# Rebuilding the head of a layer-norm and sign-weight kernel: batch 0 among the weight blocks, the shift summed on VectorE

## The chip, the cores and the metric

The kernel runs on one core of a Trainium2 chip. The metric is the device time of one execution in microseconds (us); for the kernel before, the median of three runs is 1201.01 us (1199.47 to 1201.83). One further execution was profiled: its own time is 1200.54 us, and the span of its instructions is 1198.8 us.

## The reference

There are 128 batches, each x[b] a matrix of 128 channels by 1024 time steps in float32. For each batch:

```
h   = einsum('ct,cd->dt', x[b], cond_w[subject[b]]) + bias[subject[b]]    # C = D = 128, T = 1024, 8 subjects
xn  = (h - mean(h)) * rsqrt(var(h) + 1e-5) * ln_w + ln_b                  # mean and var over the 1024
y   = xn @ sign(weight).T                                                 # 1024 x 1024
out[b] = x[b] + y * max(abs(weight)) * gamma + beta
```

Three things don't depend on the batch: the gain `max|weight| * gamma`, the transposed signs of `weight`, and the shift `(sign(weight) @ ln_b) * max|weight| * gamma + beta`, a row of 1024 that is added to every row of every output.

## The kernel before, in words

All engines run programs written out by hand and joined by semaphores; nothing is planned. The 1024 columns are K = 8 blocks of 128. The mean is taken off x ahead of the projection (`centre`, ScalarE: a sum with an accumulator, a scale by -1/T, and x minus the mean into `xc`), and the bias is kept without its own mean.

The steady loop has one window per batch. In window i TensorE runs `project(i + 1)` (8 float32 matmuls, `xc` blocks by the subject's matrix, into `h_ps`) and `large_product(i)` (32 matmuls of 128x512: 8 blocks, a high and a low part `hi` and `lo`, two halves, into `big_ps`). VectorE runs, in this order: `scale_product(i - 1)` (product times inverse deviation times gain), `take_h(i + 1)` (adds the bias), `add_x(i - 1)` (writes `ys`), `variance(i)`, `shift_x(i + 1)` (adds the shift to x in place), `low_part(i + 1)`, and `sum_partitions(i + 1)` (the squares, turned and grouped). ScalarE runs `centre(i + 2)`, then `scale_and_square(i + 1)`: `hw` = h times `ln_w` in eight pieces, `hi` = `hw` rounded, and the squares. GpSimd makes the inverse deviation with one `pow` on 128 numbers. SyncE issues all the DMAs of the loop: `store(b)`, `load(b + 4)` into one of four buffers of x, and `regroup_squares(b + 2)`, a small trip through DRAM (one put, a wait, four gets) that brings the partition sums of squares to the rows that need them. The engines take their instructions in order; one that waits holds all behind it.

The head, ahead of the loop: SyncE loads the eight weight blocks (512 KB each), x 0, the subjects' matrices, the bias broadcast to 128 partitions, x 1, gamma, beta, x 2 and x 3 (L180 to L190). ScalarE's own queue loads `ln_b` and `ln_w` as columns, 1024 pieces of four bytes each (L214 to L218). ScalarE takes the signs of block j, TensorE turns them (L339), VectorE copies them to `signT` (`keep`, L433). The shift is a large product of its own: `ln_b` is spread to `hw[:, 1]` (L437), split into `hi` and `lo`, and multiplied as batch -1 (L345), with `project(0)` inside it; VectorE turns its result into `out_shift` (L483, L487). The product of batch 0 comes after it. `max|weight|` is taken block by block on VectorE (L444) and across partitions on GpSimd (L548). Because of batch -1, the counts that the loop waits for are one higher than the batch (`big_done`, `hi_done`, `lo_done`, `hw_done`, `big_read`).

```
            pe.wait_ge(kept, K)
            pe.wait_ge(subj_id_loaded, 16)
            pe.wait_ge(subj_w_loaded, 16)
            large_product(-1, 1, False, with_projection_of_0=True)
```

## Time and profile before

| | |
|---|---|
| median of 3 runs | 1201.01 us (1199.47 to 1201.83) |
| the profiled execution's own time | 1200.54 us |
| its span | 1198.8 us |
| TensorE busy | 1179.8 us (98%), 6240 instructions |
| VectorE busy | 970.8 us (81%), 1051 instructions |
| ScalarE busy | 901.7 us (75%), 1802 instructions |
| GpSimd busy | 186.2 us (16%), 137 instructions |
| DMA | 141.22 MB, mean 118 GB/s |

The page calls TensorE's matmuls PE and its weight loads PEld, VectorE DVE, ScalarE ACT, GpSimd POOL and SyncE SP; a q behind a name is its sequencer issuing a DMA. Busy shares are averages over the span. Ends of matmuls are modelled, so times are best read from start to start.

### The profile page before, as it was taken

How to read it: one execution, taken by the hardware profiler on the slowest of the kernel's cores; microseconds unless marked ns; L12 is line 12 of the kernel's file. 1: busy time of each engine (PE TensorE's matmuls, PEld its weight loads, DVE VectorE, ACT ScalarE, POOL GpSimd, SP SyncE). 2: the span in 40 equal slices, each digit the busy share in tenths (PEclk: the TensorE clock that was granted, in tenths of full speed). 3: DMA queues.
4: the chain of work that ended last, by engine and by line, in shares of the span. 5: the costliest groups of instructions: out<-in, count | busy, mean ns of one | idle time of the engine just before them, and what ended most of it. 6: DMA issues, size and time to landing. Idle time of an engine off the chain costs nothing.

```text
span 1198.8 us, 21279 instructions
## 1 busy us (share of the span) xinstructions
PE 1179.8 (98%) x6240; PEld 1011.7 (84%) x6241; DVE 970.8 (81%) x1051; ACT 901.7 (75%) x1802; POOL 186.2 (16%) x137
## 2 busy tenths in 40 slices
PE   5999999999999999999999999999999999999998
PEld 4888888888888888888888888888888888888886
DVE  7888888878888878878878888887887888888786
ACT  6677877777777777777777777777777777777773
POOL 0011111111111111111111111111111111111111
PEclk8999999999999999999999999999999999999999
DMA  7143343343343333334334334333333433433342
GB/s 281 47 131 106 114 132 105 116 130 105 105 137 109 105 123 123 105 120 126 105 105 139 107 105 131 115 106 121 125 105 110 129 113 105 134 112 105 118 128 70
DMA packets 133884, 141.22 MB, mean 118 GB/s; under 512 B 98545, under 2 KB 99570, under 8 KB 133874
## 3 DMA queue, kind: packets, MB, share of 16 engines
q1 hardware_dynamic: 131792, 141.09, 37.6%
q10 hardware_dynamic: 2082, 0.01, 0.1%
q8 instruction: 5, 0.08, 0.0%
q14 instruction: 5, 0.04, 0.0%
HBM read 73.67 MB, written 67.37 MB: 118 GB/s over the span
## 4 chain that ended last, share of the span: by engine, by line
issue 95%; PE 1%; DVE 1%; DMA 1%; POOL 1%; POOLq 1%; ACT 0%; SPq 0%; DVEq 0%
POOL rstd L558 1%; PE big_ps L317 1%; DMA w_rows<-in_L_ffn_weight 1%; DVE signT L433 0%; PE h_ps L296 0%; POOLq L563 0%; POOLq L555 0%; ACT w_sign L261 0%; DMA sq_own<-sq_dram 0%; DVE scaled L531 0%; DMA sq_dram<-sq_group 0%; DVE ys L535 0%; DVE h L393 0%; SPq L177 0%; DVE lo L409 0%
## 5 line engine op out<-in xcount | busy, mean ns | idle before, releaser
L317 PE MATMUL big_ps<-signT,hi 128*128 128x512 f32 x2064 | 650.4, 396 | 4.6 <-DVE signT L433 2.5
L317 PE MATMUL big_ps<-signT,lo 128*128 128x512 f32 x2064 | 639.1, 390 | 0.0
L317 PEld LDWEIGHTS big_ps<-signT,lo 128*128 128x128 f32 x2064 | 387.7, 188 | 82.6
L317 PEld LDWEIGHTS big_ps<-signT,hi 128*128 128x128 f32 x2064 | 378.6, 188 | 78.2 <-issue 3.0
L247 ACT ACTIVATE hw<-h,lnw_t 128x128 f32<-128x128 f32 x1024 | 313.9, 389 | 75.9 <-DVE h L393 75.3
L558 POOL TENSOR_TENSOR rstd<-var_eps,neg_half 128x1 f32<-128x1 f32 x128 | 185.1, 1446 | 972.7 <-DVE var_eps L428 964.4
L224 ACT ACTIVATE x_copy<-xs 128x1024 f32<-128x1024 f32 x128 | 135.4, 1058 | 187.3 <-DMA xs<-in_x 187.3
L296 PEld LDWEIGHTS h_ps<-subj_w,xc 128*128 128x128 f32 x2048 | 250.0, 193 | 9.9
L296 PE MATMUL h_ps<-subj_w,xc 128*128 x2048 | 250.7, 276 | 0.0
L409 DVE TENSOR_TENSOR lo<-hw,hi 128x1024 fp32r<-128x1024 f32 x129 | 157.8, 1224 | 30.6 <-ACT hi L239 28.9
L373 DVE SCALAR_TENSOR_TENSOR scaled<-big_ps,rstd,out_gain 128x1024 f32<-128x1024 f32 x127 | 162.2, 1277 | 12.3 <-issue 10.6
L393 DVE TENSOR_TENSOR h<-h_ps,bias_dev 128x1024 f32<-128x1024 f32 x128 | 156.2, 1221 | 17.9 <-PE h_ps L296 17.1
L415 DVE TRANSPOSE_TENSOR_REDUCE sq_turn<-sq 128x32 f32<-128x1024 f32 x128 | 158.4, 1238 | 0.0
L401 DVE TENSOR_TENSOR xs<-xs,out_shift 128x1024 f32<-128x1024 f32 x128 | 155.5, 1216 | 0.0
L382 DVE TENSOR_TENSOR ys<-scaled,xs 128x1024 f32<-128x1024 f32 x127 | 154.5, 1216 | 0.0
L232 ACT ACTIVATE xc<-xs,x_mean_neg 128x1024 f32<-128x1024 f32 x128 | 147.5, 1153 | 6.5
L239 ACT ACTIVATE hi<-hw 128x1024 fp32r<-128x1024 f32 x129 | 137.1, 1062 | 4.1
L428 DVE TENSOR_REDUCE var_eps<-sq_own 128x1 f32<-128x5 f32 x128 | 20.2, 158 | 141.0 <-DMA sq_own<-sq_dram 141.0
L255 ACT ACTIVATE sq<-h 128x1024 f32<-128x1024 f32 x128 | 133.7, 1044 | 0.0
L420 DVE TENSOR_REDUCE sq_group<-sq_turn 128x4 f32<-128x32 f32 x128 | 27.0, 211 | 15.5
L227 ACT ACTIVATE x_mean_neg<-x_sum 128x1 f32<-128x1 f32 x128 | 26.0, 203 | 4.0
L224 ACT ACTIVATION_READ_ACCUMULATOR x_copy<-xs 128x1 f32 x128 | 23.8, 186 | 0.0
(26 smaller groups left out, 51.5 us busy)
## 6 DMA issues: line engine op xcount, KB each, us to landing
xs<-in_x SPq DMA_DIRECT2D x128, 512.0 KB, 3.9
out<-ys SPq DMA_DIRECT2D x127, 512.0 KB, 2.9
sq_own<-sq_dram SPq DMA_DIRECT2D x512, 0.5 KB, 2.0
w_rows<-in_L_ffn_weight SPq DMA_DIRECT2D x8, 512.0 KB, 8.1
sq_dram<-sq_group SPq DMA_DIRECT2D x128, 2.0 KB, 1.4
subj_w<-in_L_cond_weights SPq DMA_DIRECT2D x1, 512.0 KB, 12.8
bias_dev<-in_fside_8xS SPq DMA_DIRECT2D x1, 512.0 KB, 13.6
out_gain<-in_L_ffn_gamma SPq DMA_DIRECT2D x1, 512.0 KB, 8.7
```

Source lines behind the costliest of these rows:

```text
L224: nc.scalar.activation(x_copy[:], xs[:, u % UNROLL, :], ACT.Copy, accum_out=x_sum[:, par:par + 1]).then_inc(summed, 1)
L232: nc.scalar.activation(xc[:, par, :], xs[:, u % UNROLL, :], ACT.Identity, bias=x_mean_neg[:, par:par + 1]).then_inc(centred, 1)
L247: last = nc.scalar.activation(hw[:, par, k * P:(k + 1) * P], h[:, par, k * P:(k + 1) * P], ACT.Copy, scale=lnw_t[:, k:k + 1])
L296: last = nc.tensor.matmul(h_ps[:, k * P:(k + 1) * P], xc[:, par, k * P:(k + 1) * P], subj_w[:, bass.ds(s, 1), :].rearrange("c a d -> c (a ...
L317: return nc.tensor.matmul(big_ps[:, par, o:o + HALF], part[:, par, k * P:(k + 1) * P], signT[:, k, o:o + HALF], start=(k == 0 and part is hi),
L373: nc.vector.scalar_tensor_tensor(scaled[:], big_ps[:, par, :], rstd[:, par:par + 1], out_gain[:], ALU.mult, ALU.mult).then_inc(big_read, 1)
L382: nc.vector.tensor_tensor(ys[:, u % 2, :], scaled[:], xs[:, u % UNROLL, :], ALU.add)\
L393: nc.vector.tensor_tensor(h[:, par, :].rearrange("p (k d) -> p k d", k=K), h_ps[:].rearrange("p (k d) -> p k d", k=K), bias_dev[:, bass.ds ...
L401: nc.vector.tensor_tensor(xs[:, u % UNROLL, :], xs[:, u % UNROLL, :], out_shift[:], ALU.add).then_inc(shifted, 1)
L409: nc.vector.tensor_tensor(lo[:, par, :], hw[:, par, :], hi[:, par, :].bitcast(f32), ALU.subtract).then_inc(lo_done, 1)
L415: nc.vector.tensor_reduce(sq_turn[:], sq[:].rearrange("p (n d) -> p n d", d=Q), AX.X, ALU.add, apply_transpose=True).then_inc(sq_turned, 1)
L558: nc.gpsimd.tensor_tensor(rstd[:, par:par + 1], var_eps[:], neg_half[:], ALU.pow).then_inc(rstd_done, 1)
```

## The change

The product of batch -1 is gone. The kernel now does this instead:

- Batch 0 goes in between the weight blocks: x 0 and the subjects' matrices are loaded third and fourth, `centre(0)` stands behind sign 1, `project(0)` behind turn 1, and `hi` 0 behind sign 6. GpSimd makes `hw` 0 and `lo` 0. The first large product runs half by half, and its first half doesn't wait for the last blocks; `project(1)` stands within it.
- The bias comes as one row of 4 KB on ScalarE's queue and is spread over the partitions by two float32 matmuls with a row of ones.
- `max|weight|` over the partitions goes through DRAM: 128 rows of 16 bytes are written, and all of them are read back to every partition and reduced on VectorE; the reduction on GpSimd is gone.
- The dots of `ln_b` with each row of signs are eight `scalar_tensor_tensor` with an accumulator on VectorE, two behind each of the windows 2 to 5. They are turned in 32x32 blocks, written to DRAM in rows of 128 bytes, and read back as `out_shift`; two passes ahead of window 7 finish it.
- `shift_x` starts with batch 8 (`LATE`). The outputs of batches 0 to 7 are stored without the shift, and GpSimd adds it to them in DRAM with eight accumulating DMAs of 512 KB, one behind each inverse deviation of 11 to 18.
- All waits of the loop count from the batch itself. `scale_product(0)` and `add_x(0)` now stand ahead of window 2.

The diff, cut to its core:

```diff
-    for j in range(K):
+    def load_weights(j):
         sp.dma_start(w_rows[:, j, :], weight[j * P:(j + 1) * P, :]).then_inc(w_loaded[j], 16)
+
+    load_weights(0)
+    load_weights(1)
     load(0, 0)
     sp.dma_start(subj_w[:], cond_w.rearrange("s c d -> c s d")).then_inc(subj_w_loaded, 16)
-    sp.dma_start(bias_dev[:], bias.rearrange("s d -> (s d)").partition_broadcast(P)
-                 .rearrange("p (s d) -> p s d", s=S)).then_inc(bias_loaded, 16)
+    for j in range(2, K):
+        load_weights(j)
     load(1, 1)
     sp.dma_start(out_gain[:], gamma.partition_broadcast(P)).then_inc(gamma_loaded, 16)
-    sp.dma_start(out_shift[:], beta.partition_broadcast(P)).then_inc(beta_loaded, 16)
-    for b in range(2, UNROLL):
-        load(b, b)
+    load(2, 2)
+    load(3, 3)
+    sp.wait_ge(w_max_step, 1)
+    sp.wait_ge(signed, 1)
+    sp.dma_start(lnb_row, ln_b.partition_broadcast(P)).then_inc(lnb_loaded, 16)
+    sp.wait_ge(w_max_step, 3)
+    sp.wait_ge(signed, 3)
+    sp.dma_start(beta_row, beta.partition_broadcast(P)).then_inc(beta_loaded, 16)
     sp.wait_ge(eps_made, 1)
     regroup_squares(0, first=True)
+
+    sp.wait_ge(w_max_step, K + 1)
+    sp.dma_start(w_max_dram.rearrange("(p a) -> p a", p=P), w_max_pairs[:]).then_inc(w_max_put, 16)
+    sp.wait_ge(w_max_put, 16)
+    sp.wait_ge(signed, 4)
+    sp.dma_start(w_max_rows, w_max_dram.partition_broadcast(P)).then_inc(w_max_got, 16)
     regroup_squares(1)
 
-    with sp.Fori(0, B // UNROLL - 1) as g:
+    def turn_around(b, slot):
+        store(b, slot % 2)
+        load(b + UNROLL, slot)
+        regroup_squares(b + 2)
+
+    for b in range(LATE):
+        turn_around(b, b % UNROLL)
+        if b == 4:
+            sp.wait_ge(lnb_step, K + 1)
+            for q in range(NQ):
+                sp.dma_start(lnb_dram[:, q, :], lnb_turn[q * Q:q * Q + K, :]).then_inc(lnb_put, 16)
+            sp.wait_ge(lnb_put, 16 * NQ)
+            sp.dma_start(out_shift[:], lnb_dram.rearrange("k q d -> (k q d)").partition_broadcast(P))                      .then_inc(lnb_got, 16)
+    with sp.Fori(LATE // UNROLL, B // UNROLL - 1) as g:
         for u in range(UNROLL):
-            store(UNROLL * g + u, u % 2)
-            load(UNROLL * g + (u + UNROLL), u)
...
-    act.dma_start(lnb_t[:], ln_b.rearrange("(k p) -> p k", p=P), allow_slow_non_contiguous=True)\
-       .then_inc(lnb_loaded, 16)
+    act.dma_start(bias_row, bias.rearrange("(a s) d -> a (s d)", a=1)).then_inc(bias_loaded, 16)
...
+    sign(0)
+    sign(1)
     centre(0, 0, 1, False)
+    for j in range(2, 7):
+        sign(j)
+    high_part(0, 0, False)
+    sign(7)
     centre(1, 1, 1, False)
-    act.wait_ge(lnw_loaded, 16)
-    scale_and_square(0, 0, False, first=True)
+    square(0, 0, first=True)
...
+    def first_large_product():
+
+        pe.wait_ge(hi_done, 1)
+        pe.wait_ge(lo_done, 1)
+        for o in (0, HALF):
+            pe.wait_ge(kept, 5 if o == 0 else K)
+            for k in range(K):
+                for part in (hi, lo):
+                    last = product_step(0, k, part, o)
+                if o == 0 and k == 3:
+                    project(1, 1)
...
+    pe.wait_ge(one_made, 1)
+    pe.wait_ge(bias_loaded, 16)
+    for o in (0, HALF):
+        last = nc.tensor.matmul(h_ps[:, o:o + HALF], one_row, bias_row[:, o:o + HALF],
+                                start=True, stop=True)
+    last.then_inc(bias_spread, 1)
+    turn(0)
+    turn(1)
+    pe.wait_ge(bias_step, 2)
     pe.wait_ge(subj_id_loaded, 16)
     pe.wait_ge(subj_w_loaded, 16)
-    large_product(-1, 1, False, with_projection_of_0=True)
+    project(0, 0, first=True)
+    for j in range(2, K):
+        turn(j)
+    first_large_product()
...
+    nc.vector.memset(one_row, 1.0).then_inc(one_made, 1)
+    nc.vector.memset(lnb_dot[:], 0.0).then_inc(lnb_cleared, 1)
     block_max(0)
+    dve.wait_ge(bias_spread, 1)
+    nc.vector.tensor_scalar(h[:, 1, :], h_ps[:], float(T), 1.0 / T, ALU.mult, ALU.mult)              .then_inc(bias_step, 1)
     dve.wait_ge(bias_step, 1)
+    nc.vector.tensor_tensor(bias_dev[:].rearrange("p s d -> p (s d)"), h_ps[:], h[:, 1, :],
                             ALU.subtract).then_inc(bias_step, 1)
     dve.wait_ge(bias_step, 2)
+    keep(0)
+    keep(1)
+    block_max(1)
     dve.wait_ge(subj_id_loaded, 16)
+    take_h(0, 0, False)
+    for j in range(2, K):
+        keep(j)
     block_max(2)
     block_max(3)
     sum_partitions(0, first=True)
+    block_max(4)
+    take_h(1, 1, False)
+    block_max(5)
+    block_max(6)
     block_max(7)
     dve.wait_ge(w_max_step, K)
+    nc.vector.tensor_reduce(w_max_pairs[:], w_max[:].rearrange("p (a b) -> p a b", b=2),
+                            AX.X, ALU.max).then_inc(w_max_step, 1)
+    low_part(1, 1, False)
+    sum_partitions(1)
     variance(0, first=True)
+
+    def make_gain():
+
+        dve.wait_ge(w_max_got, 16)
+        nc.vector.tensor_reduce(w_max_all[:], w_max_rows, AX.X, ALU.max).then_inc(w_max_done, 1)
+        dve.wait_ge(gamma_loaded, 16)
+        dve.wait_ge(w_max_done, 1)
+        nc.vector.tensor_scalar(out_gain[:], out_gain[:], w_max_all[:, 0:1], None, ALU.mult)\
+          .then_inc(gain_done, 1)
+        dve.wait_ge(gain_done, 1)
+
+    def dot_with_lnb(j):
+
+        dve.wait_ge(signed, K)
+        dve.wait_ge(lnb_loaded, 16)
+        dve.wait_ge(lnb_cleared, 1)
+        if j:
+            dve.wait_ge(lnb_step, j)
+        nc.vector.scalar_tensor_tensor(lnb_signed, w_sign[:, j, :], 1.0, lnb_row,
+                                       ALU.mult, ALU.mult, accum_out=lnb_dot[:, j:j + 1])\
+          .then_inc(lnb_step, 1)
+
+    def turn_dots():
+
+        dve.wait_ge(lnb_step, K)
+        nc.vector.transpose(lnb_turn[:], lnb_dot[:]).then_inc(lnb_step, 1)
+
+    def make_shift():
+
+        dve.wait_ge(lnb_got, 16)
+        nc.vector.tensor_tensor(out_shift[:], out_shift[:], out_gain[:], ALU.mult)                  .then_inc(shift_step, 1)
+        dve.wait_ge(shift_step, 1)
+        dve.wait_ge(beta_loaded, 16)
+        nc.vector.tensor_tensor(out_shift[:], out_shift[:], beta_row, ALU.add)                  .then_inc(shift_step, 1)
+        dve.wait_ge(shift_step, 2)
+
+    take_h(2, 2, True)
+    make_gain()
+    scale_product(0, 0)
+    add_x(0, 0, None, False)
+    variance(1)
+    low_part(2, 0, True)
+    sum_partitions(2)
+
...
+    for i in range(2, LATE + 1):
+        if i == LATE - 1:
+            make_shift()
+        window(i, i, (i - 1) // 2 if i >= 3 else None, False, i + 1 >= LATE)
+        if i <= 5:
+            dot_with_lnb(2 * i - 4)
+            dot_with_lnb(2 * i - 3)
+        if i == 5:
+            turn_dots()
...
+    pool.wait_ge(lnw_loaded, 16)
+    pool.wait_ge(h_done, 1)
+    nc.gpsimd.tensor_tensor(hw[:, 0, :].rearrange("p (k d) -> p k d", k=K),
+                            h[:, 0, :].rearrange("p (k d) -> p k d", k=K),
+                            lnw_t[:].rearrange("p (k a) -> p k a", a=1).broadcast_to([P, K, P]),
+                            ALU.mult).then_inc(hw_done, 1)
+    pool.wait_ge(hi_done, 1)
+    pool.wait_ge(hw_done, 1)
+    nc.gpsimd.tensor_tensor(lo[:, 0, :], hw[:, 0, :], hi[:, 0, :].bitcast(f32), ALU.subtract)\
...
+    def shift_late(b):
+
+        pool.wait_ge(shift_step, 2)
+        pool.wait_ge(y_stored[b % 2], 16 * (b // 2 + 1))
+        pool.dma_start(out[b, :, :], out_shift[:], accum_op=ALU.add).then_inc(late_shifted, 16)
+
+    for b in range(2 * LATE + 4):
+        inverse_deviation(b, b % 2, b >= 2)
+        if LATE + 3 <= b < 2 * LATE + 3:
+            shift_late(b - (LATE + 3))
```

## Rows read from the trace of the kernel before

**Rows 1.** The page: the span, busy us by engine, TensorE's granted clock in slices.

```profile
span 1198.8 us, 21279 instructions
...
PE 1179.8 (98%) x6240; PEld 1011.7 (84%) x6241; DVE 970.8 (81%) x1051; ACT 901.7 (75%) x1802; POOL 186.2 (16%) x137
...
PEclk8999999999999999999999999999999999999999
```

**Rows 2.** Stretches: start:end, length, busy us, granted clock, DMA share, GB/s.

```profile
0.00:19.50 19.50, 7.34 (x65) 5.54 (x66) 13.24 (x13) 12.96 (x14) 0.71 (x7) 0.97 0.93 315
19.50:24.60 5.10, 5.10 (x20) 4.71 (x21) 4.26 (x4) 2.50 (x4) 0.00 (x0) 0.50 1.03 410
...
117.20:1193.80 1076.60, 1076.33 (x5683) 923.81 (x5681) 875.55 (x950) 819.60 (x1648) 172.82 (x119) 1.00 0.37 115
```

**Rows 3.** Timeline, TensorE, head: start, us, then what, [idle before <- releaser].

```profile
16.40 0.62 PE L339 MATMUL big_ps<-ident,w_sign 128*128 128x128 bf16 x8 [0.76 <-ACT w_sign L261]
...
19.50 1.22 PE L317 MATMUL big_ps<-signT,hi 128*128 128x512 f32 x2 [2.47 <-DVE signT L433]
...
21.37 3.62 PE L296 MATMUL h_ps<-subj_w,xc 128*128 x16
...
33.00 0.71 PE L317 MATMUL big_ps<-signT,hi 128*128 128x512 f32 x2
```

**Rows 4.** Timeline, TensorE, batch 2's product, projection 10, batch 9's product.

```profile
52.85 0.70 PE L317 MATMUL big_ps<-signT,hi 128*128 128x512 f32 x2 [1.47 <-issue]
...
115.53 1.95 PE L296 MATMUL h_ps<-subj_w,xc 128*128 x16
117.23 0.71 PE L317 MATMUL big_ps<-signT,hi 128*128 128x512 f32 x2
...
124.60 0.61 PE L296 MATMUL h_ps<-subj_w,xc 128*128 x4
```

**Rows 5.** Timeline of ScalarE's head, and one line of the DMA issues.

```profile
8.48 1.06 ACT L261 ACTIVATE w_sign<-w_rows 128x1024 bf16<-128x1024 f32 x1 [0.29 <-DMA w_rows<-in_L_ffn_weight]
...
16.71 1.06 ACT L224 ACTIVATE x_copy<-xs 128x1024 f32<-128x1024 f32 x1 [0.36 <-DMA xs<-in_x]
...
18.13 1.15 ACT L232 ACTIVATE xc<-xs,x_mean_neg 128x1024 f32<-128x1024 f32 x1
...
lnw_t<-in_L_ffn_ln_weight ACTq DMA_DIRECT2D x1, 4.0 KB, 15.0
```

**Rows 6.** Timeline, VectorE, head.

```profile
14.83 4.61 DVE L433 CAST signT<-big_ps 128x1024 fp32r<-128x1024 bf16 x4
...
21.76 2.35 DVE L444 TENSOR_REDUCE w_max<-w_rows 128x1 f32<-128x1024 f32 x2
...
35.62 0.75 DVE L478 TENSOR_SCALAR out_gain<-out_gain,w_max_all 128x1024 f32<-128x1024 f32 x1 [0.62 <-POOL w_max_all L548]
```

**Rows 7.** Timeline, VectorE and ScalarE, one steady window.

```profile
118.13 1.28 DVE L373 SCALAR_TENSOR_TENSOR scaled<-big_ps,rstd,out_gain 128x1024 f32<-128x1024 f32 x1
119.32 1.22 DVE L393 TENSOR_TENSOR h<-h_ps,bias_dev 128x1024 f32<-128x1024 f32 x1
...
122.92 0.16 DVE L428 TENSOR_REDUCE var_eps<-sq_own 128x1 f32<-128x5 f32 x1 [1.25 <-DMA sq_own<-sq_dram]
122.99 1.22 DVE L401 TENSOR_TENSOR xs<-xs,out_shift 128x1024 f32<-128x1024 f32 x1
124.15 1.23 DVE L409 TENSOR_TENSOR lo<-hw,hi 128x1024 fp32r<-128x1024 f32 x1
125.29 1.24 DVE L415 TRANSPOSE_TENSOR_REDUCE sq_turn<-sq 128x32 f32<-128x1024 f32 x1
...
126.78 1.28 DVE L373 SCALAR_TENSOR_TENSOR scaled<-big_ps,rstd,out_gain 128x1024 f32<-128x1024 f32 x1
...
120.57 2.45 ACT L247 ACTIVATE hw<-h,lnw_t 128x128 f32<-128x128 f32 x8 [0.30 <-DVE h L393]
123.05 1.06 ACT L239 ACTIVATE hi<-hw 128x1024 fp32r<-128x1024 f32 x1
```

**Rows 8.** Who waited, in total and longest; DMA issues, KB, us to landing.

```profile
ACT x_copy L224 <- DMA xs<-in_x: 187.3, 126, 3.6
...
xs<-in_x SPq DMA_DIRECT2D x128, 512.0 KB, 3.9
```

More of the change, by code:

```diff
@@ L98, in adaln_ffn @@
         var_eps = sb("var_eps", [P, 1])
+        lnb_dot = sb("lnb_dot", [P, Q])
+        lnb_turn = sb("lnb_turn", [P, Q])
+        lnb_row = w_rows[:, 0, :]
+        lnb_signed = w_rows[:, 1, :]
+        beta_row = w_rows[:, 2, :]
+        w_max_rows = w_rows[:, 3, 0:P * K // 2]
+        bias_row = ys[0:1, 0, :]
+        one_row = ys[0:1, 1, 0:P]
+        w_max_dram = nc.dram_tensor("w_max_dram", (P * K // 2,), f32).ap()
+        lnb_dram = nc.dram_tensor("lnb_dram", (K, NQ, Q), f32).ap()
         sq_dram = nc.dram_tensor("sq_dram", (NQ, Q, NQ), f32).ap()
@@ L310, in large_product @@
                             last = product_step(par, k, part, o)
-                    if k == 0 and with_projection_of_0:
-                        project(0, 0, first=True)
+                last.then_inc(big_done, 1)
+            def first_large_product():
[8 more added lines that the diff above has]
+                            project(1, 1)
                 last.then_inc(big_done, 1)
@@ L333, in _, with turn @@
             pe.wait_ge(const_made, 3)
-            for j in range(K):
+            def turn(j):
                 pe.wait_ge(signed, j + 1)
@@ L445, in block_max @@
                                         apply_absolute_value=True).then_inc(w_max_step, 1)
+            nc.vector.memset(one_row, 1.0).then_inc(one_made, 1)
+            nc.vector.memset(lnb_dot[:], 0.0).then_inc(lnb_cleared, 1)
             block_max(0)
-            block_max(1)
-            for j in range(K):
-                keep(j)
-                if j == 3:
-                    low_part(-1, 1, False)
-            dve.wait_ge(bias_loaded, 16)
-            nc.vector.tensor_scalar(h[:, 1, :], bias_dev[:].rearrange("p s d -> p (s d)"), float(T),
-                                    1.0 / T, ALU.mult, ALU.mult).then_inc(bias_step, 1)
+            dve.wait_ge(bias_spread, 1)
@@ L482, in _ @@
-            dve.wait_ge(big_done, 1)
-            nc.vector.tensor_tensor(scaled[:], big_ps[:, 1, :], out_gain[:], ALU.mult)\
-              .then_inc(big_read, 1)
-            dve.wait_ge(big_read, 1)
-            dve.wait_ge(beta_loaded, 16)
-            nc.vector.tensor_tensor(out_shift[:], scaled[:], out_shift[:], ALU.add)\
-              .then_inc(shift_step, 1)
-            variance(0, first=True)
-            low_part(1, 1, True)
-            sum_partitions(1)
-            dve.wait_ge(shift_step, 1)
@@ L496, in window @@
+            make_gain()
[4 more added lines that the diff above has]
+            sum_partitions(2)
+            def window(i, u, stores, late, shift):
                 scale_product(i - 1, u - 1)
                 take_h(i + 1, u + 1, True)
-                if not steady and i == 1:
-                    shift_x(0, 0)
-                    shift_x(1, 1)
-                add_x(i - 1, u - 1, stores)
+                add_x(i - 1, u - 1, stores, late)
@@ L502, in window @@
                 variance(i)
-                shift_x(i + 1, u + 1)
+                if shift:
+                    shift_x(i + 1, u + 1)
                 low_part(i + 1, (u + 1) % 2, True)
                 sum_partitions(i + 1)
-            for i in range(1, UNROLL):
-                window(i, i, (i - 1) // 2 if i >= 3 else None, False)
-            with dve.Fori(1, B // UNROLL - 1) as g:
-                for u in range(UNROLL):
-                    window(UNROLL * g + u, u, (UNROLL // 2) * g + (u - 1) // 2, True)
@@ L513, in _ @@
-            for u in range(UNROLL):
-                i = B - UNROLL + u
-                scale_product(i - 1, u - 1)
+            for i in range(2, LATE + 1):
[7 more added lines that the diff above has]
+                    turn_dots()
+            with dve.Fori(LATE // UNROLL, B // UNROLL - 1) as g:
+                for u in range(1, UNROLL + 1):
+                    window(UNROLL * g + u, u, (UNROLL // 2) * g + (u - 1) // 2, True, True)
@@ L516, in _ @@
+            for i in range(B - UNROLL + 1, B):
+                scale_product(i - 1, i - 1)
                 if i + 1 < B:
-                    take_h(i + 1, u + 1, True)
-                add_x(i - 1, u - 1, (i - 1) // 2)
+                    take_h(i + 1, i + 1, True)
+                add_x(i - 1, i - 1, (i - 1) // 2, True)
                 variance(i)
                 if i + 1 < B:
-                    shift_x(i + 1, u + 1)
-                    low_part(i + 1, (u + 1) % 2, True)
+                    shift_x(i + 1, i + 1)
+                    low_part(i + 1, (i + 1) % 2, True)
```

108 lines of the change are left out of this document (49 added, 59 removed).

## The prediction

> **What bounds the kernel now.** I read the page's engine shares first: TensorE is busy 1179.8 of 1198.8 us at a granted clock of 0.9 to full [rows 1]. Then the stretches: from 117.2 us to 1193.8 us TensorE is busy 1076.33 of 1076.60 us [rows 2], so the steady loop can give nothing and the change leaves its matmuls alone. One batch there costs 1.70 us of projection (115.53 to 117.23) and 7.37 us of large product, 9.07 together [rows 4]. So the question is one number: when does the large product of batch 9 start? Before, that is at 117.23 us [rows 4]; every microsecond it moves moves the end, as long as nothing later stalls. Last I read the timeline of the head and of one steady window of VectorE, because after the change VectorE has to keep that loop fed while it does new work.
>
> **What the old head costs.** The shift product starts at 19.50 us, 2.5 us after the last transposes (16.40 + 0.62) ended, and finds TensorE at the lower level: the granted clock is 0.50 in 19.5 to 24.6, and projection 0 takes 3.62 us instead of 1.95. The large product of batch 0 starts at 33.00 us [rows 2 to 4]. One more cost shows at 52.85 us, where the product of batch 2 begins after 1.47 us of idling [rows 4]: VectorE is late with `lo`. That lateness is the second thing to be followed.
>
> **The new head, step by step.** Loads: the eight weight blocks and x 0 land some 1.4 us apart (block 2 is used at 8.48, x 0, the ninth, at 16.71 [rows 5]). x 0 is now third, so it lands near 8.0 (between 7.0 and 8.5, as the 1024 four-byte pieces of `lnb_t` are gone). Centring it takes from 16.71 to 19.28 in the trace, 2.6 us [rows 5], so it ends near 10.8. The bias row on TensorE is two f32 matmuls of 512 columns; eight projections of 128 columns took 3.62 us at the low level [rows 3], so these 1024 columns cost about 3.6 us, from 3 to 6.6 us, ahead of the transposes. VectorE turns them into `bias_dev` in two passes of 1.2 us, by 9.2. Both lie beside the wait for x 0; the cover is 1.6 us. Projection 0 at the low level ends near 14.6, `take_h(0)` (1.22) near 15.9. `lnw_t` landed 15.0 us after its issue [rows 5]; it is issued at about the same time now, but with less ahead of it, so I let it land by 16. GpSimd then makes hw 0. No row shows a GpSimd pass of 128x1024. From below it is VectorE's 1.22 us, from above I allow three times that, 3.7; I take 2.45, what ScalarE needs for the same multiplication [rows 7]. That gives hw at 18.4, hi at 19.5 (1.06), lo from GpSimd at 22.0. Sign 7 stands behind hi 0 on ScalarE, so block 7 is signed at 20.5, turned at 21.4, and kept (4.61 us for four, 1.2 each [rows 6]) at 22.8. The large product of batch 0 starts at 22.0, 11.0 us earlier than 33.00. The Trainium skill (GPSIMD Engine Reference, section 3.1) has 4497 ns for 2048 f32 elements of `tensor_tensor`; by that both passes would be near 2.25 us and this start 0.4 us earlier.
>
> The clock: 2.5 us of idling went with the fall before. Now the gap is from turn 6 (about 18.2) to turn 7 (20.6), 2.4 us, so I assume the low level again for the first 5.1 us of the product, as in the trace, a cost of 2.5 us of TensorE time, and nothing if it doesn't fall.
>
> **VectorE's chain to window 2.** Call D(w) the start of `scale_product(w-1)`. After keep 7 at 22.8 stand: maxima 2 and 3 (2.35 for two [rows 6]) 25.15; `sum_partitions(0)` (1.49, from 125.29 to 126.78 [rows 7]) 26.65; maximum 4, 27.8; `take_h(1)` 29.0; maxima 5 to 7, 32.5; the pairs 32.7; lo 1, 33.95; sum 1, 35.4; variance 0 and `take_h(2)` 36.8. The maximum goes to DRAM and back meanwhile (two transfers of 1.5 to 2.5 us from 32.7: 37). `make_gain` is a reduction of 512 columns (0.65) and the 0.75 of [rows 6], 38.4; scale 0, add 0 and variance 1 to 41.0; lo 2, 42.2; sum 2, 43.7. So D(2) = 43.7, while the products of batches 1 and 2 start at 35.6 and 44.7. TensorE is some 8 us ahead of the old kernel here, and so is VectorE.
>
> **What the dots take back.** A steady window of VectorE repeats after 8.65 us (118.13 to 126.78) [rows 7]. Its chain is: scale, take_h ends 2.4 us after D, ScalarE makes hw (2.45) and hi (1.06), lo then starts 6.0 after D, and ends 7.25 after D; turn and sum end it at 8.65. Removing `shift_x` (1.22) gives nothing, since lo waits for hi anyway: variance at +4.8 plus the shift reach +6.0, and hi comes at the same time. Two dots after the sum do lengthen it, for nothing runs under them that the next window needs. Each is one `scalar_tensor_tensor` with an accumulator. The nearest row is the scale's, 1.28 us [rows 7]; from below 0.75, `tensor_scalar` on the same columns [rows 6], from above double, 2.5. I take 1.28, so 2.55 for a pair, and a window of 11.2 against TensorE's 9.07. TensorE stalls on `lo` once D(w) is more than 10.8 - 7.25 = 3.5 us behind the end of product w-1.
>
> Window by window: x 4 is loaded only after y 0 (41), lands 3.9 us later [rows 8], is centred by 47.9, so ScalarE starts hw 3 late, lo 3 starts at 51.5, and D(3) = 51.5 + 2.6 + 2.55 = 56.6. D(4) = 67.8, D(5) = 79.0, D(6) = 90.3 with the 32-column transpose. D(7) = 98.95; `make_shift` puts two dependent passes of 1.25 us ahead of its scale, so lo 8 ends at 98.95 + 2.5 + 7.3 = 108.75, the product of batch 8 starts at 108.85 and that of batch 9 at 117.9. SyncE holds the four small puts, the wait and the broadcast of `out_shift` behind window 5; store 5 and load 9 go out 1.7 us late, which an 11.2 us window covers. Result: 117.9 against 117.23, plus 0.7 us. Of the 9 us won at the start all is given back: TensorE alone would have been at 44.7 + 7 x 9.07 = 108.2.
>
> **The late shift.** Eight accumulating DMAs of 512 KB from GpSimd's queue join windows 11 to 18. ScalarE's wait for x is already 187.3 us in 126 times [rows 8], so x is not early; but it is hidden. The engines ran at 410 GB/s when full [rows 2], so 512 KB more is 1.3 us of transfer per window if it meets the x load and none if not. An x that is 1.3 us late enters every second window, so up to 0.65 each, 5.2 in all, less what VectorE gained since window 9 (0.42 per window). Bounds 0 and 5; I take 0.5, as the wait reached 3.6 us without TensorE stalling after 117 us. It also occupies GpSimd beside the inverse deviation, which has 7 us of room in a window.
>
> The sum: span 1198.8 + 0.7 + 0.5 = 1200.0, and 1.74 around it (1200.54 - 1198.8), 1201.7 us; the median of three before is 1201.0.
>
> **Rivals.** (a) VectorE arrives at window 2 earlier and the dots cost less than a scale: x 0 at 7.0, a GpSimd pass at 1.3 and no wait for the maximum bring D(2) to about 41, dots of 1.1 take another 1.4 off. That is 3 to 4 us less, 1198. For it: all these terms lie inside their bounds; against: only if most go one way. (b) The lead is kept: the dots hide (ScalarE's chain shorter, or a perf mode giving 0.75 a dot), TensorE is the bound at 108.2, 1192. Against it: nothing in [rows 7] lets lo start before +6.0. (c) The dots run at half rate. They are the only instructions here with an accumulator and two SBUF sources; at 2.45 each the eight cost 9.4 us more, from the third pair on undiluted: 1211. The place is windows 2 to 5 and it decides as soon as a dot is over 1.5 us. The Trainium skill (Vector Engine (DVE) Microarchitecture Reference, section 7) says such an instruction with two non-bf16 SBUF sources halves its throughput; here `w_sign` is bf16 and `lnb_row` is not, so it should not apply, and no row of this trace has such a pair. (d) The accumulating DMAs push x and the squares' round trip behind VectorE's room, at 0.65 a window: 1206. For it: the load-to-landing of x is the last wait of ScalarE in nearly every window; against: DMA is busy only 0.37 of the time [rows 2].
>
> **Chances.** Forecast 0.34, (a) 0.26, (b) 0.10, (c) 0.10, (d) 0.20. Range 1194 to 1208: it holds the forecast, (a) and (d), and leaves out (b) and (c) at 0.2. Its own range for the likeliest is 1199 to 1204. A change below 0.2% (2.4 us) can't be told from none: faster than that takes (b), most of (a) and a little of the forecast, 0.36; slower takes (c), (d) and a little, 0.33; the rest 0.31.
>
> **What would show it.** The start of the product of batch 0 (22.0), D(2) (43.7), a dot's duration (1.28), the period in windows 3 to 5 (11.2, with TensorE idle about 2 us ahead of each product), the start of the product of batch 9 (117.9), and a share of TensorE under 99.9% between 140 and 210 us if (d) holds. I am wrong if the windows with dots are no longer than 9.1 us, or if TensorE idles after batch 9.

## The result, and the profile after

The changed kernel takes 1218.1 us (median of 4, 1217.7 to 1218.9) against 1200.9 for the kernel before, measured beside it: ratio 1.0145, interval 1.0127 to 1.0162. The forecast was 1201.7 with a range up to 1208, so the change is slower by 1.45% where no difference was the likeliest, and outside the range. The profiled execution has a span of 1215.9 us and a time of 1217.7.

The page of the kernel after, lines that answer to [rows 1]:

```profile
span 1215.9 us, 21182 instructions
...
PE 1181.6 (97%) x6212; PEld 1010.7 (83%) x6213; DVE 964.7 (79%) x1060; ACT 898.3 (74%) x1793; POOL 188.1 (15%) x146
```

TensorE's busy time is 2 us more than before and the span 17.1 us longer: nearly all of the loss is idling. Where it idles is found by listing the starts of the projections, which should follow each other after 9.07 us once the kernel is steady. TensorE's timeline after, projection 10 and the product of batch 9 behind it, as in [rows 4]; the product of batch 0 heads the list:

```profile
22.11 0.77 PE L378 MATMUL big_ps<-signT,hi 128*128 128x512 f32 x1 [0.77 <-issue]
...
118.65 1.95 PE L346 MATMUL h_ps<-subj_w,xc 128*128 x16
120.41 0.69 PE L378 MATMUL big_ps<-signT,hi 128*128 128x512 f32 x2
```

The product of batch 0 starts 10.9 us earlier than before. The product of batch 9 starts at 120.41 against 117.23: by then the whole gain is gone and 3.2 us more. Projections 11 to 14 follow at 9.1 us. Then projection 15 is late, and each up to the 22nd, where eight accumulating DMAs run: from projection 14 (155.00) to 22 (241.67) it takes 86.67 us where eight batches of 9.07 are 72.6, so 14.1 us are lost. 3.2 and 14.1 make the 17.1 us to within 0.2. The stretches of after, in the columns of [rows 2]:

```profile
145.93:241.67 95.74, 85.27 (x433) 71.88 (x432) 65.80 (x73) 62.28 (x127) 19.55 (x18) 0.98 0.59 142
241.67:1211.00 969.33, 969.33 (x5121) 832.25 (x5119) 784.07 (x856) 736.59 (x1481) 151.58 (x108) 1.00 0.37 115
```

In the middle stretch TensorE stands still for 10.5 us, and the granted clock is 0.98, since it falls to the lower level (1.2 GHz) after some of these stops: that is the rest of the 14.1 (85.27 us busy where nine batches at full clock take 81.7). The last two columns say what is unusual. The DMA share goes from 0.37 to 0.59 while the bytes go only from 115 to 142 GB/s. So the transfers there hold the engines longer than their bytes need.

One window of that stretch, after, the rows of SyncE's and GpSimd's queues and of whoever waits for them:

```profile
209.93 0.87 POOL L674 DMA_DIRECT2D out<-out_shift  x1
...
211.98 1.06 ACT L268 ACTIVATE x_copy<-xs 128x1024 f32<-128x1024 f32 x1 [3.24 <-DMA xs<-in_x]
...
212.18 0.32 SPq L191 DMA_DIRECT2D sq_dram<-sq_group  x1
...
217.30 1.74 SPq L197 DMA_DIRECT2D sq_own<-sq_dram  x4
```

and the same trip of the squares in two windows of the kernel before:

```profile
118.24 0.32 SPq L171 DMA_DIRECT2D sq_dram<-sq_group  x1
...
119.64 1.74 SPq L177 DMA_DIRECT2D sq_own<-sq_dram  x4
...
144.21 0.32 SPq L171 DMA_DIRECT2D sq_dram<-sq_group  x1
...
146.13 1.74 SPq L177 DMA_DIRECT2D sq_own<-sq_dram  x4
```

SyncE issues the gets (`sq_own`) when the put (`sq_dram`, 2 KB) has landed. Before, that is 1.40 us after the put's issue in three windows of four, and 1.8 to 3.1 us in nearly every fourth (1.92 in the one of 144.21), in the changed kernel too; why it is every fourth stays open. Beside an accumulating DMA it is 2.9 to 5.1 us; here 5.12.

What the put waits for stands in the trace as well. The DMAs issued from 209 to 213 us, with the time from issue to landing, and a stretch shortly before the put lands, in the columns of [rows 2]:

```profile
out<-out_shift POOLq DMA_DIRECT2D x1, 512.0 KB, 7.2
sq_dram<-sq_group SPq DMA_DIRECT2D x1, 2.0 KB, 5.1
...
214.90:217.20 2.30, 2.30 (x10) 1.85 (x9) 1.44 (x2) 1.96 (x7) 0.00 (x0) 0.88 0.00 0
```

The accumulating DMA, issued at 209.93, lands at 217.1; the put, issued at 212.18, at 217.3, although the DMA engines have moved nothing since 214.9 (DMA share 0.00). In all eight windows the put lands 0.2 to 0.4 us behind the accumulating DMA, and in the 24 such windows of e2, e4 and e7 below it lands 0.15 to 0.8 us behind. So the put pays for the time until the accumulating DMA has landed (5.0 to 7.2 us from its issue), which is longer than the time for which that DMA keeps the engines busy.

The put then holds everything. The chain of work that ended last runs through it in each of these windows, and through nothing of TensorE; two pieces of it:

```profile
212.18 5.10 DMA sq_dram<-sq_group
...
224.25 4.31 DMA sq_dram<-sq_group
```

Between the two stand the gets, the variance, `shift_x`, `lo` and the sum of the squares, which ends in the next put. This circle takes 12.07 us here, where TensorE needs 9.07, and with a put of 1.40 us it would take 8.4 (an estimate: 12.07 less 3.7). The store and the next load stand behind the gets on SyncE's queue, so x comes late too, though the load itself lands 4.0 us after its issue, as before (3.9). One reason why it meets the put every time: `shift_late(b)` follows `inverse_deviation` on GpSimd, which follows the variance, which waits for the trip itself. Whatever delays the trip delays the next accumulating DMA by as much, and the two stay together for eight windows. The waits of the engines from 136 to 240 us (in total, times, longest), after:

```profile
ACT x_copy L268 <- DMA xs<-in_x: 24.5, 10, 4.2
DVE var_eps L505 <- DMA sq_own<-sq_dram: 23.3, 9, 4.0
```

and before:

```profile
ACT x_copy L224 <- DMA xs<-in_x: 15.3, 11, 1.8
...
DVE var_eps L428 <- DMA sq_own<-sq_dram: 11.9, 12, 1.3
```

A window has 9.07 us and VectorE's chain in it 8.65 [rows 7], so a wait whose longest grows from 1.3 to 4.0 us can't be covered for long. On the page, two lines price the accumulating DMA: the queue's 2.2% of a span of 1215.9 us is 26.7 us of all 16 engines, 3.3 us for each of the eight, and each lands 5.9 us after its issue:

```profile
q0 software_dynamic: 1152, 4.19, 2.2%
...
out<-out_shift POOLq DMA_DIRECT2D x8, 512.0 KB, 5.9
```

The Trainium skill (DMA: Bandwidth & Descriptors, Issuing engines are not separate DMA queues) states that transfers issued from different engines run on the same 16 DMA engines. The trace agrees, by the put's 1.40 against 5.12 us. Another section of that page (Queues, rings and completion order) says that a DMA engine drains a whole packet of one queue, typically 9 to 17 descriptors, before it switches to another. What the page of the profile counts as packets are single transfers, 144 to one of these DMAs, nine on each of the 16 engines; if those nine are one packet in that sense, a put waits for all of them. The trace agrees: in the windows with an accumulating DMA the put's first bytes move 2.0 to 2.3 us after its issue, about when the accumulation's transfers end, and 0.8 us after it in the kernel before. What is left of the delay, up to 2 us in the window shown, lies between the put's last bytes and its landing.

The head. VectorE's timeline after, from the wait for the maximum on; `DVE L447` is `scale_product`, `L568` a dot:

```profile
39.24 0.69 DVE L554 TENSOR_REDUCE w_max_all<-w_rows 128x1 f32<-128x512 f32 x1 [1.18 <-DMA w_rows<-w_max_dram]
...
59.02 1.28 DVE L447 SCALAR_TENSOR_TENSOR scaled<-big_ps,rstd,out_gain 128x1024 f32<-128x1024 f32 x1
...
65.04 1.23 DVE L486 TENSOR_TENSOR lo<-hw,hi 128x1024 fp32r<-128x1024 f32 x1 [2.40 <-ACT hi L284]
...
67.63 1.22 DVE L568 SCALAR_TENSOR_TENSOR w_rows<-w_sign,w_rows 128x1024 f32<-128x1024 bf16 x1
68.78 0.08 DVE L568 DVE_READ_ACCUMULATOR w_rows<-w_sign,w_rows 128x1 f32 x1
69.00 1.23 DVE L568 SCALAR_TENSOR_TENSOR w_rows<-w_sign,w_rows 128x1024 f32<-128x1024 bf16 x1
...
70.15 1.28 DVE L447 SCALAR_TENSOR_TENSOR scaled<-big_ps,rstd,out_gain 128x1024 f32<-128x1024 f32 x1
```

A window with a pair of dots lasts 70.15 - 59.02 = 11.13 us. Note the 2.40 us that VectorE stands idle ahead of `lo`: one dot with its read (1.30) fits into it with 1.1 us to spare, two (2.6) don't, and here the pair stands behind the sum, where nothing is waited for.

### The profile page after: what moved, and what is told of

It reads as the page before. It is cut to its first block, busy times and chain, and to the rows that moved or that the text cites. A ratio compares the mean times of both kernels' runs of the same rounds, so it can differ in the third digit from the quotient of the medians.

```text
span 1215.9 us, 21182 instructions
## 1 busy us (share of the span) xinstructions
PE 1181.6 (97%) x6212; PEld 1010.7 (83%) x6213; DVE 964.7 (79%) x1060; ACT 898.3 (74%) x1793; POOL 188.1 (15%) x146
## 4 chain that ended last, share of the span: by engine, by line
PE 79%; DVE 8%; DMA 7%; ACT 2%; issue 2%; SPq 2%; DVEq 0%; POOL 0%; POOLq 0%; ACTq 0%
PE big_ps L378 63%; PE h_ps L346 16%; DMA sq_dram<-sq_group 3%; DMA sq_own<-sq_dram 2%; DVE sq_turn L492 2%; DVE lo L486 2%; SPq L197 1%; DVE xs L476 1%; ACT hw L299 1%; DMA xs<-in_x 1%; DVE h L468 1%; ACT hi L284 1%; DVE scaled L447 0%; DMA w_rows<-w_max_dram 0%; DVE w_max L516 0%
## 5 line engine op out<-in xcount | busy, mean ns | idle before, releaser
L667 POOL TENSOR_TENSOR rstd<-var_eps,neg_half 128x1 f32<-128x1 f32 x128 | 176.3, 1377 | 1005.4 <-DVE var_eps L505 1005.4
L447 DVE SCALAR_TENSOR_TENSOR scaled<-big_ps,rstd,out_gain 128x1024 f32<-128x1024 f32 x127 | 162.3, 1278 | 8.0 <-issue 7.8
L486 DVE TENSOR_TENSOR lo<-hw,hi 128x1024 fp32r<-128x1024 f32 x127 | 155.2, 1222 | 16.8 <-ACT hi L284 15.1
L476 DVE TENSOR_TENSOR xs<-xs,out_shift 128x1024 f32<-128x1024 f32 x120 | 145.9, 1215 | 0.0
```

The lines of the kernel that those rows point to most:

```text
L447: nc.vector.scalar_tensor_tensor(scaled[:], big_ps[:, par, :], rstd[:, par:par + 1], out_gain[:], ALU.mult, ALU.mult).then_inc(big_read, 1)
L476: nc.vector.tensor_tensor(xs[:, u % UNROLL, :], xs[:, u % UNROLL, :], out_shift[:], ALU.add).then_inc(shifted, 1)
L486: nc.vector.tensor_tensor(lo[:, par, :], hw[:, par, :], hi[:, par, :].bitcast(f32), ALU.subtract).then_inc(lo_done, 1)
L667: nc.gpsimd.tensor_tensor(rstd[:, par:par + 1], var_eps[:], neg_half[:], ALU.pow).then_inc(rstd_done, 1)
```

## The experiments

Two theories stood at the start for the 14.1 us: the accumulating DMAs by themselves, or VectorE's lateness (caused by the dots) that makes them bite. VectorE's lateness is told below by how long after the start of the same window's projection on TensorE, that is, after the end of the product that it takes up, `scale_product` starts; 0.5 us is the least that occurs, and TensorE stops when it comes to more than some 3.5. For the head: the dots' 2.5 us a window, or a later D(2). Ratios are against the kernel before on the same chip; three chips were used, on which it takes 1202.9 (e1 to e4), 1210.0 (e5 to e8) and 1199.4 us (e9 to e12).

**e1: the late shift left out.** In `inverse_deviation`'s loop on GpSimd:

```diff
-                if LATE + 3 <= b < 2 * LATE + 3:
-                    shift_late(b - (LATE + 3))
```

> The changed kernel without its eight accumulating DMAs (outputs 0 to 7 lack the shift; nothing else is left out). In the trace of the changed kernel the intervals between projections 14 to 22 are 9.81 to 12.97 us instead of 9.07, 14.1 us in all. Theory A, the accumulating DMAs cause them: 1218.1 - 14.1 = 1204.0. Rival B, VectorE is too late after the dots and would have stalled there anyway: no change, 1216 to 1218.

Measured 1204.2 us, ratio 1.0011 [1.0000, 1.0022]. The 14 us are gone and TensorE has no stop after projection 12. The head is as late as in the changed kernel (projection 10 at 117.93 against 118.65).

**e2: the dots left out**, the accumulating DMAs kept. The two waits for the dots' count are changed to match.

```diff
-                if i <= 5:
-                    dot_with_lnb(2 * i - 4)
-                    dot_with_lnb(2 * i - 3)
```

> The changed kernel without its eight dots (the shift is then computed from zeros, so it lacks the ln_b term; DMAs, both shift passes and the late shift stay). Theory A, VectorE's chain of 11.1 us in windows 2 to 5 against 9.07 costs the whole lead of the head: the product of batch 9 starts near 109 to 111 instead of 120.35, about 10 us less, 1208; the accumulating DMAs still cost up to 14. Rival, the chain is bound by x 4 and the trip for the squares whatever the dots do: 1214 or more.

Measured 1217.0 us, 1.0108 [1.0092, 1.0125]: a miss. Eight dots of 1.3 us are gone, yet projection 10 comes at 115.17, only 3.5 us earlier than in the changed kernel, and the accumulating DMAs cost no less than with the dots: from projection 14 (151.46) to 22 (240.53) 16.5 us are lost.

**e3: neither.** Both edits above.

> The changed kernel without the eight accumulating DMAs and without the eight dots (outputs 0 to 7 lack the shift, and the shift of the others lacks its ln_b term). If the two costs are separate and the head alone is what it looks like in the trace (the third projection after the start at 42.98 against 49.44, and 2.6 us of stalls less): 1201 - 9 + 1 = 1193. If the two costs overlap, the sum of what e1 and e2 win is larger than what this wins.

Measured 1200.5 us, 0.9977 [0.9964, 0.9989]: a miss too, by 7 us. TensorE stops without any dot, ahead of projections 9 and 10 (11.54 and 12.17 us apart). What is late there, in the timeline of e3:

```profile
91.65 0.35 SPq L241 DMA_DIRECT2D out_shift<-lnb_dram  x1
...
92.52 0.43 SPq L180 DMA_DIRECT2D xs<-in_x  x1
...
93.97 0.32 SPq L191 DMA_DIRECT2D sq_dram<-sq_group  x1
...
96.16 1.22 DVE L580 TENSOR_TENSOR out_shift<-out_shift,out_gain 128x1024 f32<-128x1024 f32 x1 [2.22 <-DMA out_shift<-lnb_dram]
...
100.17 1.06 ACT L268 ACTIVATE x_copy<-xs 128x1024 f32<-128x1024 f32 x1 [7.94 <-DMA xs<-in_x]
...
100.33 1.76 SPq L197 DMA_DIRECT2D sq_own<-sq_dram  x4
...
102.88 3.68 PE L346 MATMUL h_ps<-subj_w,xc 128*128 x16 [2.30 <-ACT xc L276]
```

The broadcast of `out_shift` into 128 partitions, x 9 and the squares' put meet: the put holds the gets back 6.4 us, ScalarE waits 7.94 us for x, and projection 9 finds TensorE at the lower clock level (3.68 us). None of these transfers accumulates, and yet the put lands only at 100.3, 0.2 us behind the x load that was issued before it. The changed kernel has the same meeting, milder (x 9 lands 6.5 us after its issue, the put takes 2.9), in windows that are over 11 us long anyway. Where the dots go, SyncE's trip of the shift takes their place; so e2 and e3 understate the dots. Between e2 and e3, on one chip, the accumulating DMAs are worth 16.5 us with no dot in either.

**e4: one accumulating DMA in every eighth window**, so that VectorE could catch up between them. `shift_late(n)` then follows window 11 + 8n.

> The changed kernel with the same eight accumulating DMAs, but one in eight windows instead of one in every window. Theory A, each DMA delays VectorE by 1.5 to 3 us through the small put that waits behind it, and VectorE then gains 0.42 us a window: seven quiet windows hide one delay of up to 3 us, so 1204 to 1206, near e1. Rival C, each DMA takes TensorE's time at once, through memory or a shared port, and nothing is made good: 1216 to 1218.

Measured 1217.0 us, 1.0111 [1.0090, 1.0133]: a miss. The windows that are too long sum to some 14 us, as in a row; the longest takes 12.81 us. That window, in the timeline of e4:

```profile
219.33 0.89 POOL L674 DMA_DIRECT2D out<-out_shift  x1
...
221.62 0.32 SPq L191 DMA_DIRECT2D sq_dram<-sq_group  x1
...
226.23 1.75 SPq L197 DMA_DIRECT2D sq_own<-sq_dram  x4
```

The put needs 4.61 us, as in the changed kernel, and the `scale_product` of that window starts 2.57 us behind TensorE's projection, though 0.42 us gained a window over eight should have brought it down to 0.5. The windows between gain up to 0.4 us each where the put lands in 1.40; in every fourth it takes longer (2.57 at 185.3), and VectorE falls back by about what the other three gained. The theory of the lateness isn't empty, though: the DMAs at 293.3 and 367.1 us meet VectorE 0.5 and 1.4 us late and cost TensorE nothing, while the six that meet it 2.2 to 2.6 us late cost 1.0 to 3.7 us each. The delay comes from the DMA, and how much of it reaches TensorE depends on VectorE's room.

**e5: the same bytes in four times as many DMAs.** One quarter (256 columns, 128 KB) in each of the windows 11 to 42.

```diff
-                pool.dma_start(out[b, :, :], out_shift[:], accum_op=ALU.add).then_inc(late_shifted, 16)
+                pool.dma_start(out[b, :, 256 * q:256 * (q + 1)], out_shift[:, 256 * q:256 * (q + 1)], accum_op=ALU.add).then_inc(late_shifted, 16)
```

> The changed kernel, all of it, with each accumulating DMA cut into four of 256 columns, one behind each of 32 inverse deviations (11 to 42) instead of one whole one behind each of 8. The same bytes. Theory D: an accumulating DMA of 512 KB occupies the 16 DMA engines for some 3.3 us (q0: 2.2% of the span for eight) and holds the small put of the squares, 1.4 us when alone, to 2.9 to 5.1 us; a quarter holds it by under 1 us, which VectorE's room takes: 1204 to 1206. Rival E, what costs is a fixed price of each DMA of GpSimd's queue (issue, descriptors, port) whatever its size: 32 of them cost more than 8, 1218 or more.

Measured 1211.8 us, 1.0014 [1.0002, 1.0025], all the work done. The squares' trip in e5, beside a quarter:

```profile
159.44 0.32 SPq L191 DMA_DIRECT2D sq_dram<-sq_group  x1
...
160.84 1.74 SPq L197 DMA_DIRECT2D sq_own<-sq_dram  x4
```

Back at 1.40 us, and so it is in 22 of the 32 windows; the other ten, 1.9 to 3.1 us, are of the kind that the kernel before has as well. A quarter lands some 0.5 us before the put would anyway. The page of e5 has the queue's time:

```profile
q0 software_dynamic: 4608, 4.20, 3.1%
...
out<-out_shift POOLq DMA_DIRECT2D x32, 128.0 KB, 3.1
```

3.1% of 1210.2 us over 32 are 1.17 us for a quarter, 4.7 us for 512 KB, more than the 3.3 of the whole one. So it is not the sum of DMA time that costs, but whether the one DMA ahead of the put lands before the put would.

**e6: the same 512 KB as a plain copy** into a scratch tensor, on the same queue in the same windows.

> The changed kernel with the eight accumulating DMAs turned into plain copies of out_shift to a DRAM buffer of its own, same queue, size and place (outputs 0 to 7 lack the shift). If the bytes and the place are what costs, 1216 to 1218. If it is the accumulation, which keeps the engines 3.3 us for 512 KB against some 1.3 us for a plain load, a put is held by 1 us at most: 1204 to 1208.

Measured 1213.5 us, 1.0023 [1.0014, 1.0033]. The page of e6:

```profile
q0 software_dynamic: 1152, 4.19, 0.9%
...
scratch<-out_shift POOLq DMA_DIRECT2D x8, 512.0 KB, 2.9
```

The plain copy holds the engines 1.4 us and lands after 2.9, the accumulating one 3.3 and 5.9. The bytes and the packets are the same, so the price is the accumulation's. With it e5 fits: DMAs that land after 3.1 and 2.9 us are hidden, one that lands after 5.9 isn't.

**e7: the kernel before with eight accumulating DMAs** after windows 11 to 18 and nothing else.

> The kernel before with eight accumulating DMAs of 512 KB from GpSimd's queue behind inverse deviations 11 to 18 and nothing else changed (they add a block of the weights to outputs 0 to 7). If they cost by themselves what they cost in the changed kernel: 1201 + 14 = 1215. If it takes the lateness of VectorE that the dots left behind: 1201 to 1205.

Measured 1232.3 us, 1.0185 [1.0168, 1.0202]. The old kernel, without any dot, loses 22 us to them, 18.7 of it from projection 14 to 22. So the cost needs neither the dots nor the changed head. Whether it needs a late VectorE is another question: on this chip VectorE is 3.1 us late at the first of these DMAs even in the old kernel, where the trace of the kernel before, from another execution, has 1.8, falling to 0.5 six windows on. What these DMAs cost an old kernel with that much room wasn't run.

**e8 and e9: the dots moved under the wait for `hi`**, one per window between `add_x` and `variance` (the first ahead of `make_gain`, where VectorE waits for the maximum), the two passes of `make_shift` in windows 10 and 11, the shift's trip through DRAM on GpSimd's queue instead of SyncE's, `LATE` = 12, and quarters. The core of the edit on VectorE:

```diff
+            DOTS = {2: [1], 3: [2], 4: [3], 5: [4], 6: [5], 7: [6], 8: [7]}
             take_h(2, 2, True)
+            dot_with_lnb(0)
             make_gain()
...
                 add_x(i - 1, u - 1, stores, late)
+                if isinstance(i, int):
+                    for j in DOTS.get(i, ()):
+                        dot_with_lnb(j)
...
                 variance(i)
```

> The changed kernel with the same work, placed otherwise: dot 0 ahead of make_gain, dots 1 to 7 one per window (2 to 8) between add_x and variance, where VectorE waited 2.4 us for hi; the two shift passes in the same place of windows 10 and 11; the DRAM trip of the dots on GpSimd's queue, so that SyncE isn't held; LATE 12, and the accumulating DMAs in 48 quarters behind inverse deviations 15 to 62. Theory D: TensorE is then the bound but for x 4 (2.4 us in windows 2 and 3): the product of batch 9 starts near 111, 1195 to 1197. If e5 shows that quarters cost, 1205 or more.

Measured 1211.7 us, 1.0019 [1.0008, 1.0030] on the chip where the kernel before takes 1210. Projections 8 to 25 have no stop, and projection 10 is at 107.87, 9.0 us before that of e7, which has the old head on this chip. But the lead is lost in stops later in the loop (projection 127 at 1186.64). On this chip the squares' gets land 2.4 us after their issue, in e5 to e8, against 2.0 in the kernel before and 2.1 in e9. What else makes those stops wasn't isolated. So the same kernel was run again elsewhere, as e9.

> The kernel of e8 once more, on one chip with e12, since the chip of e8 ran the kernel before at 1210 us, with the squares' trip landing in 2.4 us instead of 2.0. Theory D: in the trace of e8 the product of batch 9 started 10 us before that of the changed kernel, and the rest was lost later to VectorE, which had no room on that chip. Where the kernel before runs at 1201 to 1203, this should be at 0.993 to 0.996 of it. Rival F, the lead is given back on any chip, as VectorE's own chain sets the steady loop: 1.000 to 1.002.

Measured 1192.0 us, 0.9937 [0.9923, 0.9950]: 7.4 us faster than the kernel before. A window with a dot in it, in the timeline of e9:

```profile
82.32 1.27 DVE L441 SCALAR_TENSOR_TENSOR scaled<-big_ps,rstd,out_gain 128x1024 f32<-128x1024 f32 x1
...
85.77 1.22 DVE L562 SCALAR_TENSOR_TENSOR w_rows<-w_sign,w_rows 128x1024 f32<-128x1024 bf16 x1
...
88.34 1.22 DVE L480 TENSOR_TENSOR lo<-hw,hi 128x1024 fp32r<-128x1024 f32 x1 [1.15 <-ACT hi L278]
...
90.88 1.28 DVE L441 SCALAR_TENSOR_TENSOR scaled<-big_ps,rstd,out_gain 128x1024 f32<-128x1024 f32 x1
```

The window is 8.56 us with a dot in it, as long as an old one without (8.65), and the idle time ahead of `lo` is 1.15 instead of 2.40. TensorE loses 1.7 us ahead of projections 4 and 5 and then doesn't stop again; the stretch of e9 from 107 to 1168 us:

```profile
107.00:1168.00 1061.00, 1061.00 (x5615) 911.48 (x5614) 859.69 (x937) 814.96 (x1638) 210.46 (x168) 1.00 0.43 122
```

**e10: e9 with the old reduction of the maximum on GpSimd**, no DRAM trip for it.

> e9's kernel, and max|weight| over the partitions by the one reduction on GpSimd that the kernel before used (0.38 us there) instead of the trip through DRAM with its reduction of 512 columns. make_gain waited 1.2 us for that trip in the changed kernel and the reduction took 0.69, so y 0 is stored and x 4 loaded some 1.9 us earlier, and the two stalls of TensorE ahead of products 3 and 4 (0.5 and 1.5 us) shrink: 1 to 2 us under e9. Rival, x 4 isn't what they wait for: as e9.

Measured 1194.3 us, 0.9954 [0.9940, 0.9967], 2.3 us slower than e9: a miss. GpSimd's and VectorE's timeline in e10:

```profile
34.20 1.36 POOL L655 PARTITION_ALL_REDUCE w_max_all<-w_max_row  x1 [11.91 <-DVE w_max_row L535]
...
42.52 0.59 POOL L663 TENSOR_TENSOR rstd<-var_eps,neg_half 128x1 f32<-128x1 f32 x1 [6.96 <-issue]
43.25 1.28 DVE L437 SCALAR_TENSOR_TENSOR scaled<-big_ps,rstd,out_gain 128x1024 f32<-128x1024 f32 x1 [2.86 <-POOL rstd L663]
```

The maximum is ready at 35.6, 3.7 us before the 39.24 of the changed kernel, but GpSimd does nothing for 6.96 us behind the reduction, and the inverse deviation that VectorE needs next stands there. Its variance was ready at 36.8, so some 5.7 us of the 6.96 are no wait for it. The trip that I had followed as a cost is the cheaper way. By how much isn't clean: projection 10 is 3.05 us later than in e9, but 1.2 us of that come from the granted clock in the product of batch 0 (0.85 from projection 1 to 2 against 1.00), and whether the edit has a part in that wasn't isolated.

**e11: e10 without the late shift.**

> e10's kernel without the 48 accumulating quarters (outputs 0 to 11 lack the shift). If the quarters hide on this chip, within 0.1% of e10; if each of the 48 costs 0.2 us, 10 us less, 0.008 of the time.

Measured 1195.4 us, 0.9964 [0.9950, 0.9977], no faster than e10. From projection 10 to 127 both traces take 1061.58 us, so the 48 quarters of e10 cost nothing there.

**e12: e5 again, on the chip of e9.**

> The kernel of e5 once more: the changed kernel with its accumulating DMAs in quarters. On the chip of e5 it stood at 1.0014 of the kernel before, as e1 without any (1.0011) on another. Here 1.001 to 1.003, and 5 to 8 us above e9 if the dots' place is worth the 10 us that the traces show at batch 9.

Measured 1201.9 us, 1.0022 [1.0013, 1.0032], projection 10 at 117.75. e5 is repeated, and the two are on one chip now: from e12 to e9 the place of the dots, of the shift passes and of their trip is worth 9.9 us, with LATE at 12 and 48 quarters in place of 32.

## Why the prediction was wrong, step by step

**The late shift** is the step that failed: a term of 0.5 us, with an upper bound of 5, measured 14 (e1). Its price was the transfer's 1.3 us at full rate, and its victim the x load. The first is wrong by what e6 shows: an accumulating DMA holds the engines 3.3 us and lands after 5.9, a plain one 1.4 and 2.9. The second was the wrong victim: the x load lands 4.0 us after its issue as before, and it is the put that pays. I had a row of the squares' trip before me ([rows 7], the variance's wait of 1.25 us) and treated the trip as fixed, while 8.65 of the 9.07 us in a window are spoken for. The 0.42 us that VectorE was to gain in each window was set off against the cost; with every fourth put late it is far less, in e4 next to nothing. Rival (d) had the right place and the trip of the squares in it, pushed behind VectorE's room, at 0.65 us a window; it measured 1.8. The argument against it, a DMA share of 0.37, is an average and says nothing about who stands in front of a 2 KB put. The bound from above was no bound at all: no row of the trace held an accumulating DMA, and I took the bandwidth of another kind of transfer as its dearest case.

**The start of the head.** The product of batch 0 starts at 22.11 (forecast 22.0). The parts are close as well: x 0 is taken up at 7.87 (8.0), sign 7 ends at 20.51 (20.5). Two misses cancel: `take_h(0)` ends 0.5 us late at 16.4 (15.9), and GpSimd's first pass takes 1.90 us and its second 2.36 (2.45 each), so that the sum is partly luck. The granted clock was 0.50 over the first 5.1 us of that product, as assumed. Half of the 4497 ns that the Trainium skill (GPSIMD Engine Reference, section 3.1) has for 2048 elements, 2.25 us, is an estimate for each pass; the trace has 1.90 for the broadcast multiplication and 2.36 for the subtraction.

**D(2)**: forecast 43.7, measured 46.27. The pairs of maxima are done at 33.5 instead of 32.7, and the trip through DRAM takes 5.7 us from there, not 4.3, so VectorE waits 1.18 us at 39.24, and y 0, whose store frees the buffer for x 4, is late with it. This delay of 2.6 us passes nearly undiminished through the windows with dots (59.02 and 70.15 against 56.6 and 67.8) to the product of batch 9, at 120.4 and not 117.9. That is the second term that was mis-sized, and it is the 3.2 us of the head where 0.7 were forecast.

**The dots.** A dot takes 1.22 us and 0.08 for its accumulator (forecast 1.28), the window 11.13 (11.2), and TensorE gives back the whole lead, as followed window by window. Rival (c), half rate, is out by those rows. The Trainium skill (Vector Engine (DVE) Microarchitecture Reference, section 7) says that two non-bf16 sources in SBUF halve the throughput of such an instruction; one is bf16 here, and the trace agrees that it isn't halved, with 1.22 us. Rival (b), the dots hidden, is what e9 does by moving them. The working had its room in hand: "nothing in [rows 7] lets lo start before +6.0" also says that VectorE idles there, 2.4 us with `shift_x` gone, and that a dot in it is free.

**SyncE's trip of the shift** was costed at 1.7 us under an 11.2 us window. That it met x 9 and the squares' put was left out. In the changed kernel it lies in windows that are too long anyway; e3 shows it for itself, at 7.94 us of waiting for x. A cover that is another cost of the same change is not a saving: it has to be named as the next in line.

**Signs of being wrong.** "If TensorE idles after batch 9" is what happened, and a TensorE share under 99.9% between 140 and 210 us, the sign for (d), is there: 85.27 of 95.74 us.

## What to carry to other kernels

Price a new DMA by how long one of it takes to land, and look for the smallest transfer issued behind it that somebody waits for, since that one landed only after it here; an accumulating DMA beside a loop with a DRAM round trip wants to be cut into pieces (128 KB here) rather than spread out in time; spreading helped here only in the two windows where VectorE had room. Put extra work of an engine where its timeline already waits for another, not at the window's end: the same eight dots, with the shift's passes and its trip, cost the whole lead in one place and under 2 us in the other. When two suspected costs overlap, taking one away may only bring the other out, so undo both and, as in e9, build the version in which both are hidden.
